# Hybrid block (scan, two expert networks, attention): work around the scan's chunk boundaries and two shared chunks of the expert network are placed elsewhere

## Chip, cores, metric

The kernel runs on one core of a Trainium2 chip. The metric is the device time of one execution in microseconds, the median over runs. The profile is of one execution.

## What is computed

The input x is 8 x 256 x 128 in float32, 2048 rows of 128. Four layers follow each other, each added to x and each ahead of it normalised by row:

```python
x = x + ssm(layernorm(x))      # selective scan, 256 inner channels, 16 states
x = x + ffn(layernorm(x))      # router, shared network, 8 experts of 128 -> 512 -> 128, 2 per row
x = x + attention(layernorm(x))
x = x + ffn(layernorm(x))      # the same weights again
```

The scan's core, for each channel d and state n:

```python
h = h * exp(A * dt_t) + xc_t * B_t * dt_t
y_t = sum_n(h * C_t)
y = (y + xc * D) * silu(z)
out = residual + y @ W_out.T
```

The feed-forward layer:

```python
out = silu(xf @ Ws1 + bs1) @ Ws2 + bs2                 # shared, all rows
for e in range(8):
    h = silu(xf @ We1[e] + be1[e]) @ We2[e] + be2[e]
    out = out + w[:, None] * h                         # w is 0 but for two experts of a row
```

## The kernel before

Each engine has its own queue, written out by hand; semaphores order them. The 2048 rows are handled as four chunks of 512 columns (`NCH = 4`, `CT = 4` tiles of 128 rows in each).

**The scan.** Channels lie on the partitions, in two halves h. A loop over `NG2 = 32` pairs g of states (`NP = 8` pairs m = 0 to 7 for each chunk c) does four scans u per pair, two states by two halves. For each pair: TensorE spreads the row of B over the partitions (`spread_b`) and the rows of C (`spread_c`), and turns the inputs of the second state (`turn_in`). ScalarE makes the decays (L1449), copies C out (L1456) and scales inputs (L1474). VectorE makes the inputs of the first state (`inputs`, L1613) and runs the scans (L1625). GpSimd multiplies each scan's result by C (L1323), and TensorE adds the products over the states with an identity (`sum_state`, L1832) in banks 4 and 5. Four buffers of results (`hst`) go round: scan k + 4 waits for sum k.

At a chunk's end the sums must be read before banks 4 and 5 take the next chunk's. VectorE does that in `gate_y` (L1632: sums plus xc * D, one instruction for each half), which stands behind all four scans of pair m = 0 of the next chunk and the inputs of pair m = 1. TensorE's first sum of the new chunk waits for it. GpSimd multiplies by silu(z) (L1329), behind its products of m = 0; TensorE projects with W_out (`project_y`, L1839, eight matmuls in bank 7) between the second and the third sum of m = 0; VectorE adds the residual (`residual`, L1644) at the end of m = 1. GpSimd also makes step sizes (`step_size`, L1297) and step inputs (`step_input`, L1302) of the next chunk, one in each of the pairs m = 1 to 4. `turn_dtx` turns those inputs at m = 5 and 6, also through bank 7.

**The feed-forward layer** is run twice (k = 0 and 1). Ahead of it rows are turned, routed and given slots, sorted by expert. The shared network goes by chunk c: `shared1` (L693, four matmuls of 512 columns, for blocks b of the 512 hidden values), an activation on ScalarE (L410), `shared2` (L702, sixteen matmuls of 128 columns), and `add_shared` on VectorE (L571). Before the stream of experts VectorE compares 32 lane masks (L565), TensorE sums them into slots (`slots`, L736), VectorE makes the row index from these (L582), and GpSimd starts the gathers (L457) with it; a further chain on VectorE gives the experts' numbers and copies the first weights (L608).

The stream itself has `NB = 39` items of up to 128 rows and one expert each. TensorE's order in item n: turn gathered rows n + 2, first layer of n + 1 (`layer1`, L763), second layer of n (`layer2`, L772). VectorE copies weights (L608) and adds results (L615, L619), ScalarE does the activations (L422), and GpSimd scatters finished rows (L463) and gathers new ones. After the last scatter SP reads the results back and VectorE combines them (L667).

The shared chunks 0 and 1 are done ahead of the slots. `shared1(2)` stands between `shared2(1)` and the slots, `shared2(2)` behind the slots, and its addition behind item 8. `shared1(3)` is laid over items 12 to 15, one block in each, and `shared2(3)` and its addition stand behind the last item.

A float32 matmul leaves two records in the trace, so a layer of an item, four matmuls, is 8 records.

Of the kernel before, what the change touches and what calls it, by code (L numbers as in the profile page):

```python
# [10 lines left out]
ALU = mybir.AluOpType  # L11
# [4 lines left out]
def hybrid_block_kernel(nc, t, out):  # L16
# [18 lines left out]
    with ExitStack() as ctx:  # L35
# [74 lines left out]
        LAST = 3 * WR  # L110
# [266 lines left out]
        def sum_bank(c):  # L377
            return bank[(4, 5, 7, 6)[c]]
# [9 lines left out]
        def shared_bank(c, b):  # L388
            return bank[b if c < NCH - 1 else 6 + b % 2][:]

        def ffn_scalar(a, k, ln):
# [39 lines left out]
            for b in range(NI):  # L431
                shared(2, b)
# [3 lines left out]
            for n in range(NB):  # L436
                if n + 2 < NQ:
                    x_out(n + 2)
                if n + 1 < NB:
                    hidden(n + 1)  # L440
                if LAST <= n < LAST + NI:
                    shared(NCH - 1, n - LAST)
# [54 lines left out]
        def ffn_vector(v, k, ln):  # L497
# [136 lines left out]
            for n in range(NB):  # L634
# [3 lines left out]
                if n == 2 * WR:  # L638
                    add_shared(2)

# [10 lines left out]
            add_shared(3)  # L651
# [25 lines left out]
        def ffn_tensor(pe, k):  # L677
# [7 lines left out]
            def shared1(c, bs=range(NI)):  # L685
                for b in bs:
                    if c == NCH - 1 and b == 1:
                        pe.wait_ge(f["x"], NCH - 1 + k * RUN["x"])
                    if c == NCH - 1 and b >= 2:
                        pe.wait_ge(f["h"], c * NI + b - 1 + k * RUN["h"])  # L690
                    elif 0 < c < NCH - 1:
                        pe.wait_ge(f["h"], (c - 1) * NI + b + 1 + k * RUN["h"])
# [3 lines left out]
            def shared2(c):  # L696
                pe.wait_ge(f["h"], c * NI + NI + k * RUN["h"])
                if c == NCH - 1:
                    pe.wait_ge(f["tr_i"], (k + 1) * RUN["tr_i"])
                for n in range(CT):  # L700
# [4 lines left out]
                last.then_inc(f["l2"], 1)  # L705
# [36 lines left out]
            shared1(2)  # L742
            for r in range(4):
                slots(r)
            shared2(2)

            def turn(n):
# [3 lines left out]
                else:  # L751
                    pe.wait_ge(f["h"], (NCH - 1) * NI + k * RUN["h"])
# [31 lines left out]
            for n in range(NB):  # L784
# [6 lines left out]
                layer2(n)  # L791
                if LAST <= n < LAST + NI:
                    shared1(NCH - 1, (n - LAST,))
            shared2(3)
# [450 lines left out]
        def _(pool):  # L1245
# [58 lines left out]

            for h in range(2):
# [5 lines left out]
            for g in range(NG2):  # L1311
                c, m = g // NP + 1, g % NP
                if c == 1 and m in (1, 3):
                    step_input(c, m // 2)
                if 1 < c < NCH and m in (1, 2):
                    step_size(c, m - 1)
                if 1 < c < NCH and m in (3, 4):
                    step_input(c, m - 3)
                for u in range(4):
# [4 lines left out]

# [599 lines left out]
```

## Time and profile before

| what | value |
|---|---|
| median of 3 runs | 753.0 us (752.35 to 753.09) |
| profiled execution | 745.3 us, its span 743.5 us |
| TensorE busy | 647.6 us, 87% of the span |
| VectorE busy | 540.6 us, 73% |
| ScalarE busy | 483.7 us, 65% |
| GpSimd busy | 399.7 us, 54% |
| mean granted clock of TensorE | 0.942 |

The scan's pairs run from 65 to 274 us of the span, the first feed-forward layer from 274 to 409, attention to about 606, the second feed-forward layer to the end. Busy shares are means over these stages; the limit of each has to be read from its own rows.

### The profile page before, as it was taken

What the parts mean: (1) busy time and instruction counts of PE and PEld (TensorE: products, weight loads), DVE (VectorE), ACT (ScalarE), POOL (GpSimd) and SP (SyncE); (2) the same over time, 40 slices, a digit from 0 to 9 for tenths busy, and PEclk for the clock granted to TensorE, in tenths of its full rate; (3) what the DMA queues carried; (4) which work ended last, traced back from release to release, by engine and by line L of the source; (5) the groups of instructions that cost most, each with busy time, mean ns of one, the idle gap of its engine ahead of it and who ended that gap; (6) DMA issues with size and microseconds to landing.
All of it is one profiled execution on the core that took longest, in us unless ns stands there. A gap on an engine that the chain in (4) does not pass through costs nothing.

```text
span 743.5 us, 14374 instructions
## 1 busy us (share of the span) xinstructions
PE 647.6 (87%) x4493; PEld 457.7 (62%) x4493; DVE 540.6 (73%) x1289; ACT 483.7 (65%) x1219; POOL 399.7 (54%) x390
## 2 busy tenths in 40 slices
PE   4898997898898968999994798999999959899990
PEld 2356454454444425789994566666666646798990
DVE  5985997997997994855554688777777856754555
ACT  6778995896895866267663466766566554367660
POOL 3926998997996872277772121112221002477760
PEclk9995999999998999999998599999999989999996
DMA  6900000000000002011114000000000011111115
GB/s 160 277 1 0 1 2 0 0 2 1 0 0 2 1 5 110 4 55 52 50 52 135 1 1 1 2 1 2 1 2 1 2 48 67 30 54 49 54 45 173
DMA packets 24851, 26.85 MB, mean 36 GB/s; under 512 B 5605, under 2 KB 17434, under 8 KB 24778
## 3 DMA queue, kind: packets, MB, share of 16 engines
q1 hardware_dynamic: 20458, 17.29, 7.6%
q0 software_dynamic: 4320, 8.64, 3.9%
q8 instruction: 39, 0.64, 0.4%
q14 instruction: 34, 0.28, 0.1%
HBM read 16.48 MB, written 9.44 MB: 35 GB/s over the span
## 4 chain that ended last, share of the span: by engine, by line
PE 51%; DVE 12%; DMA 2%; ACT 2%; issue 2%; POOL 1%; DVEq 0%; SPq 0%; POOLq 0%
PE banks L763 10%; PE banks L772 9%; PE banks L1103 7%; PE banks L1136 3%; PE banks L1832 3%; PE banks L1117 3%; PE banks L1108 3%; PE banks L693 2%; PE banks L702 2%; DMA arena<-results 2%; DVE X L667 1%; DVE conv L1625 1%; DVE st_six L281 1%; PE banks L1124 1%; DVE arena L940 1%
## 5 line engine op out<-in xcount | busy, mean ns | idle before, releaser
L1323 POOL TENSOR_TENSOR conv<-conv,bcr 128x512 f32<-128x512 f32 x128 | 160.0, 1271 | 28.7 <-DVE conv L1625 27.3
L1625 DVE TENSOR_TENSOR_SCAN conv<-decay,banks 128x512 f32<-128x512 f32 x128 | 149.3, 1204 | 16.7 <-PE banks L1832 9.3
L1832 PE MATMUL banks<-conv,ident 128*128 128x512 f32 x256 | 140.6, 632 | 15.3 <-DVE xnT L1632 11.0
L863 ACT ACTIVATE arena<-banks,ngm 128x128 f32<-128x128 f32 (+1 forms) x256 | 86.6, 422 | 69.4 <-DVE ngm L933 69.4
L422 ACT ACTIVATE conv<-banks,arena 128x128 f32<-128x128 f32 x240 | 68.5, 369 | 35.8 <-PE banks L763 35.1
L1033 POOL TENSOR_SCALAR arena<-arena,own 128x256 f32<-128x256 f32 x28 | 25.3, 920 | 111.0 <-ACT arena L889 111.0
L1449 ACT ACTIVATE decay<-arena,Am 128x510 f32<-128x510 f32 x128 | 84.8, 713 | 0.0
L772 PE MATMUL banks<-we,conv 128*128 (+1 forms) x624 | 82.8, 276 | 0.8 <-ACT conv L422 0.7
L457 POOL DMA_INDIRECT arena<-rows_x,trow x64 | 63.4, 991 | 33.2 <-issue 16.1
L463 POOL DMA_INDIRECT results<-arena,trow x64 | 66.0, 1031 | 23.1 <-issue 14.6
L772 PEld LDWEIGHTS banks<-we,conv 128*128 128x128 f32 x624 | 75.9, 192 | 1.4 <-ACT conv L422 1.4
L1832 PEld LDWEIGHTS banks<-conv,ident 128*128 128x128 f32 x256 | 43.8, 196 | 46.6 <-POOL conv L1323 28.1
L763 PE MATMUL banks<-arena 128*128 (+1 forms) x480 | 65.2, 280 | 1.8 <-DVE arena L608 1.8
L1103 PE MATMUL banks<-arena 32*128 32x128 f32 (+1 forms) x512 | 62.4, 364 | 2.5 <-DVE arena L926 2.5
L763 PEld LDWEIGHTS banks<-arena 128*128 128x128 f32 x480 | 59.9, 196 | 4.0 <-DVE arena L608 2.1
L1456 ACT ACTIVATE bcr<-banks 128x512 f32<-128x512 f32 x64 | 37.7, 588 | 36.3 <-PE banks L1803 35.8
L619 DVE SCALAR_TENSOR_TENSOR arena<-banks,rows_in,arena 128x128 f32 (+1 forms) x78 | 27.4, 351 | 41.0 <-PE banks L772 40.5
L932 DVE TENSOR_REDUCE ngm<-banks 128x2 f32<-128x256 f32 x64 | 27.1, 423 | 39.4 <-PE banks L1108 39.4
L1474 ACT ACTIVATE xpad<-D,BT 128x256 f32<-128x256 f32 x128 | 54.3, 500 | 0.0
L1823 PEld LDWEIGHTS banks<-ident,xpad 128*128 128x128 f32 x256 | 32.3, 144 | 31.1 <-issue 27.0
L1613 DVE TENSOR_TENSOR banks<-banks,arena 128x512 f32<-128x512 f32 x64 | 43.4, 678 | 2.4 <-PE banks L1795 2.1
L1103 PEld LDWEIGHTS banks<-arena 32*128 32x128 f32 x512 | 35.5, 195 | 15.3 <-issue 12.1
(255 smaller groups left out, 1253.6 us busy)
## 6 DMA issues: line engine op xcount, KB each, us to landing
rows_x<-D SPq DMA_DIRECT2D x16, 256.0 KB, 2.3
arena<-results SPq DMA_DIRECT2D x8, 512.0 KB, 6.8
we<-in_L_ffn_We SPq DMA_DIRECT2D x1, 2048.0 KB
we<-in_L_ffn_We SPq DMA_DIRECT2D x8, 256.0 KB
X<-in_L_attn_a_x SPq DMA_DIRECT2D x4, 256.0 KB, 3.9
arena<-rows_x,trow POOLq DMA_INDIRECT x64, 2.5
results<-arena,trow POOLq DMA_INDIRECT x64
out<-X SPq DMA_DIRECT2D x4, 256.0 KB, 2.3
```

The source lines that it names most:

```text
L422: last = nc.scalar.activation(hbT[:, n % WR, b, :], bank[2 + n % 2][:, b * P:(b + 1) * P], ACT.Silu, bias=wst[n % WR][:, FI + b:FI + b + 1])
L457: nc.gpsimd.indirect_dma_start(xrow[:, u, :], None, rows_x[k], bass.IndirectOffsetOnAxis(ap=trow[:, n:n + 1], axis=0))\
L463: nc.gpsimd.indirect_dma_start(results, bass.IndirectOffsetOnAxis(ap=trow[:, n:n + 1], axis=0), yall[:, tile(n)], None, bounds_check=2 * T ...
L763: last = nc.tensor.matmul(bank[2 + n % 2][:, b * P:(b + 1) * P], wst[n % WR][:, b * P:(b + 1) * P], xall[:, tile_of(at_expert[n], n)], sta ...
L772: last = nc.tensor.matmul(bank[4 + n % 2][:, 0:C], hbT[:, n % WR, b, :], flat[:, expert(at_expert[n], W1 + b * C, C)], start=(b == 0), sto ...
L863: last = nc.scalar.activation(PR[:, t % 2, j, at:at + kw], score_bank(t, j)[:, at:at + kw], ACT.Exp, bias=ngm[:, t % 2, h, qt, w:w + 1])
L1103: nc.tensor.matmul(score_bank(t, j)[:, P * qt:P * qt + P * (qt + 1)], qm[r, b % 2, g, qt * P:(qt + 1) * P], kT[r, b % 2, 0:P * (qt + 1)], ...
L1323: nc.gpsimd.tensor_tensor(hst[:, u, :], hst[:, u, :], Csb[:, i % 2, :], ALU.mult).then_inc(m3_hc, 1)
L1449: nc.scalar.activation(decay[:, u, :, 1:S], dt_[:, h, cols(c)].rearrange("p (b t) -> p b t", b=BPC)[:, :, 1:S], ACT.Exp, scale=Am[:, h, n: ...
L1474: last = nc.scalar.activation(bdx[:, g % 2, q, :], dtxT[:, c % 2, q, :], ACT.Copy, scale=BT[:, c * CT + q, n:n + 1])
L1625: nc.vector.tensor_tensor_scan(hst[:, u, :], decay[:, u, :, :].rearrange("p b t -> p (b t)"), src[:], 0.0, ALU.mult, ALU.add).then_inc(m3_ ...
L1832: nc.tensor.matmul(bank[4 + h][:], ident[:], hst[:, u, :], start=(m == 0 and u < 2), stop=(m == NP - 1 and u >= 2)).then_inc(m3_ns, 1)
```

## The change

In the scan: `gate_y` of the previous chunk is split by half, the first behind scan 1 and the second behind scan 2 of pair m = 0. GpSimd's gate products (now `gated`) move to the start of pairs m = 1 and 2, the projection is split into two halves at m = 2 and 3, the residual moves to m = 4, and the step sizes of chunks 2 and 3 move to earlier pairs.

In the feed-forward layer: `shared1(2)` is laid over items 2 to 5 and `shared2(2)` over items 7 to 10, a quarter in each; `shared1(3)` over items 18 to 21 and `shared2(3)` over items 23 to 26. All their first layers use bank 6, both second layers bank 7. The additions stand behind items 12 and 28.

```diff
--- before.py
+++ after.py
@@ -107,7 +107,7 @@
 
         NQ = 2 * T // P
         NB, UB, WR, AHEAD = NQ + NE - 1, 16, 4, 3
-        LAST = 3 * WR
+        MID, LAST = 2, 18
         EW = FI + NI + NI * C + C
         w1 = sb("w1", [P, FI])
         w2 = sb("w2", [P, NI, C])
@@ -375,7 +375,7 @@
         X_AT, Z_AT = (0, 4, 6, 10), (2, 8, 12, 14)
 
         def sum_bank(c):
-            return bank[(4, 5, 7, 6)[c]]
+            return bank[(4, 5, 7, 7)[c]]
 
         def rows_known(engine, k, c):
             if k == 0:
@@ -386,7 +386,7 @@
                 engine.wait_ge(FS["sv"], c // 2 + 1)
 
         def shared_bank(c, b):
-            return bank[b if c < NCH - 1 else 6 + b % 2][:]
+            return bank[b if c < 2 else 6][:]
 
         def ffn_scalar(a, k, ln):
             f = FS
@@ -428,8 +428,6 @@
                     shared(c, b)
             a.wait_ge(f["nx"], 2 + k * RUN["nx"])
             nc.scalar.activation(inb_id[:, :, 0, :], inb, ACT.Copy, scale=p32[:, 0:1]).then_inc(f["nx"], 1)
-            for b in range(NI):
-                shared(2, b)
             x_out(0)
             x_out(1)
             hidden(0)
@@ -438,8 +436,10 @@
                     x_out(n + 2)
                 if n + 1 < NB:
                     hidden(n + 1)
+                if MID <= n < MID + NI:
+                    shared(2, n - MID)
                 if LAST <= n < LAST + NI:
-                    shared(NCH - 1, n - LAST)
+                    shared(3, n - LAST)
             a.wait_ge(f["ge"], 1 + k * RUN["ge"])
             nc.scalar.activation(gex[:], gex[:], ACT.Exp).then_inc(f["ga"], 1)
             a.wait_ge(f["ge"], 2 + k * RUN["ge"])
@@ -635,8 +635,10 @@
                 result(n)
                 if n + WR - 1 < NB:
                     weights(n + WR - 1)
-                if n == 2 * WR:
+                if n == MID + NI + CT + 2:
                     add_shared(2)
+                if n == LAST + NI + CT + 2:
+                    add_shared(3)
 
             v.wait_ge(f["ga"], 2 + k * RUN["ga"])
             then(nc.vector.tensor_reduce(gsum[:], gex[:], AX_X, ALU.add))
@@ -648,7 +650,6 @@
             then(nc.vector.reciprocal(wk[:, 3, :], wk[:, 2, :]))
             then(nc.vector.tensor_tensor(wk[:, 2, :], wk[:, 3, :], wk[:, 1, :], ALU.mult))
 
-            add_shared(3)
             assert g[0] == (k + 1) * RUN["g"], g[0] - k * RUN["g"]
             for c in range(NCH if k else 2):
                 combine(v, k, c, 0)
@@ -683,26 +684,28 @@
                 last.then_inc(f["tr"], 1)
 
             def shared1(c, bs=range(NI)):
+                if c == 2 and bs[0] == 0:
+                    pe.wait_ge(f["tr_i"], (k + 1) * RUN["tr_i"])
                 for b in bs:
-                    if c == NCH - 1 and b == 1:
-                        pe.wait_ge(f["x"], NCH - 1 + k * RUN["x"])
-                    if c == NCH - 1 and b >= 2:
-                        pe.wait_ge(f["h"], c * NI + b - 1 + k * RUN["h"])
-                    elif 0 < c < NCH - 1:
-                        pe.wait_ge(f["h"], (c - 1) * NI + b + 1 + k * RUN["h"])
+                    if c >= 2:
+                        pe.wait_ge(f["h"], c * NI + b + k * RUN["h"])
+                    elif c == 1:
+                        pe.wait_ge(f["h"], b + 1 + k * RUN["h"])
                     nc.tensor.matmul(shared_bank(c, b), w1[:, b * P:(b + 1) * P], xT[:, c * CW:(c + 1) * CW],
                                      start=True, stop=True).then_inc(f["l1"], 1)
 
-            def shared2(c):
-                pe.wait_ge(f["h"], c * NI + NI + k * RUN["h"])
-                if c == NCH - 1:
-                    pe.wait_ge(f["tr_i"], (k + 1) * RUN["tr_i"])
-                for n in range(CT):
+            def shared2(c, ns=range(CT)):
+                if ns[0] == 0:
+                    pe.wait_ge(f["h"], c * NI + NI + k * RUN["h"])
+                    if c == NCH - 1:
+                        pe.wait_ge(f["x"], NCH - 1 + k * RUN["x"])
+                for n in ns:
                     for b in range(NI):
                         last = nc.tensor.matmul(sum_bank(c)[:, n * C:(n + 1) * C],
                                                 hsT[c % 2][:, b, n * P:(n + 1) * P], w2[:, b, :],
                                                 start=(b == 0), stop=(b == NI - 1))
-                last.then_inc(f["l2"], 1)
+                if ns[-1] == CT - 1:
+                    last.then_inc(f["l2"], 1)
 
             for c in range(NCH):
                 pe.wait_ge(f["xt"], c + 1 + k * RUN["xt"])
@@ -739,17 +742,15 @@
                 if r == 3:
                     last.then_inc(f["ic"], 1)
 
-            shared1(2)
             for r in range(4):
                 slots(r)
-            shared2(2)
 
             def turn(n):
                 pe.wait_ge(f[f"ld{n % UB}"], landed(k) + 16 * (n // UB + 1))
                 if n >= 2:
                     pe.wait_ge(f["bx"], n - 1 + k * RUN["bx"])
                 else:
-                    pe.wait_ge(f["h"], (NCH - 1) * NI + k * RUN["h"])
+                    pe.wait_ge(f["h"], 2 * NI + k * RUN["h"])
                 nc.tensor.transpose(bank[n % 2][:, 0:P], xrow[:, n % UB, 0:C], ident[:]).then_inc(f["bt"], 1)
 
             at_expert = {}
@@ -789,9 +790,14 @@
                 if n + 2 < NB:
                     at_expert[n + 2] = expert_of(pe, n + 2)
                 layer2(n)
+                if MID <= n < MID + NI:
+                    shared1(2, (n - MID,))
+                if MID + NI + 1 <= n < MID + NI + 1 + CT:
+                    shared2(2, (n - (MID + NI + 1),))
                 if LAST <= n < LAST + NI:
-                    shared1(NCH - 1, (n - LAST,))
-            shared2(3)
+                    shared1(3, (n - LAST,))
+                if LAST + NI + 1 <= n < LAST + NI + 1 + CT:
+                    shared2(3, (n - (LAST + NI + 1),))
 
         AS = {q: sem(f"a_{q}") for q in ("r0", "r", "t", "ta", "tv", "qm", "s", "m", "e", "o", "oe", "ot", "rd", "y",
                                          "xb")}
@@ -1302,6 +1308,10 @@
                 nc.gpsimd.tensor_tensor(dtx[:, h, cols(c)], dt_[:, h, cols(c)], xc[:, h, cols(c)], ALU.mult)\
                     .then_inc(m2_dx, 1)
 
+            def gated(c, h):
+                pool.wait_ge(m3_ya, 2 * c + h + 1 + 2)
+                nc.gpsimd.tensor_tensor(ybuf[:, h, :], ybuf[:, h, :], zs[:, h, cols(c)], ALU.mult).then_inc(m3_y, 1)
+
             for h in range(2):
                 step_size(0, h)
             for h in range(2):
@@ -1311,23 +1321,22 @@
             for g in range(NG2):
                 c, m = g // NP + 1, g % NP
                 if c == 1 and m in (1, 3):
-                    step_input(c, m // 2)
-                if 1 < c < NCH and m in (1, 2):
-                    step_size(c, m - 1)
+                    step_input(1, m // 2)
+                if c == 1 and m in (5, 7):
+                    step_size(2, m // 6)
+                if c > 1 and m in (1, 2):
+                    gated(c - 2, m - 1)
                 if 1 < c < NCH and m in (3, 4):
                     step_input(c, m - 3)
+                if c == 2 and m == 6:
+                    step_size(3, 0)
+                if c == 3 and m == 0:
+                    step_size(3, 1)
                 for u in range(4):
                     k, i = 4 * g + u, 2 * g + u // 2
                     pool.wait_ge(m3_cs, i + 1 + 2)
                     pool.wait_ge(m3_sc, k + 1 + NR)
                     nc.gpsimd.tensor_tensor(hst[:, u, :], hst[:, u, :], Csb[:, i % 2, :], ALU.mult).then_inc(m3_hc, 1)
-
-                if g and g % NP == 0:
-                    c = g // NP - 1
-                    for h in range(2):
-                        pool.wait_ge(m3_ya, 2 * c + h + 1 + 2)
-                        nc.gpsimd.tensor_tensor(ybuf[:, h, :], ybuf[:, h, :], zs[:, h, cols(c)], ALU.mult)\
-                            .then_inc(m3_y, 1)
 
             pool.wait_ge(st_tab, 16 * 7)
             nc.gpsimd.tensor_scalar(p32[:], dest[:, 0:1], -1.0, 32.0, ALU.add, ALU.mult).then_inc(st_p32, 1)
@@ -1625,9 +1634,9 @@
                 nc.vector.tensor_tensor_scan(hst[:, u, :], decay[:, u, :, :].rearrange("p b t -> p (b t)"), src[:],
                                              0.0, ALU.mult, ALU.add).then_inc(m3_sc, 1)
 
-            def gate_y(c):
-
-                for h in range(2):
+            def gate_y(c, hs=range(2)):
+
+                for h in hs:
                     v.wait_ge(m3_ns, (c + 1) * 2 * NS - 1 + h + NR)
                     nc.vector.scalar_tensor_tensor(out=ybuf[:, h, :], in0=xc[:, h, cols(c)], scalar=Dv[:, h:h + 1],
                                                    in1=bank[4 + h][:], op0=ALU.mult, op1=ALU.add).then_inc(m3_ya, 1)
@@ -1652,15 +1661,17 @@
                 c, m = g // NP, g % NP
                 scan(g, 0)
                 scan(g, 1)
+                if c and m == 0:
+                    gate_y(c - 1, (0,))
                 scan(g, 2)
+                if c and m == 0:
+                    gate_y(c - 1, (1,))
                 if g + 1 < NG2:
                     inputs(g + 1, 0)
                 scan(g, 3)
                 if g + 1 < NG2:
                     inputs(g + 1, 1)
-                if c and m == 0:
-                    gate_y(c - 1)
-                if c and m == 1:
+                if c and m == 4:
                     residual(c - 1)
             v.wait_ge(m3_x, NCH - 1)
             for c in range(NCH - 1):
@@ -1832,13 +1843,14 @@
                 nc.tensor.matmul(bank[4 + h][:], ident[:], hst[:, u, :], start=(m == 0 and u < 2),
                                  stop=(m == NP - 1 and u >= 2)).then_inc(m3_ns, 1)
 
-            def project_y(c):
+            def project_y(c, ns=range(CT)):
                 pe.wait_ge(m3_y, 2 * c + 2)
-                for n in range(CT):
+                for n in ns:
                     for h in range(2):
                         last = nc.tensor.matmul(bank[7][:, n * C:(n + 1) * C], ybuf[:, h, n * P:(n + 1) * P],
                                                 wboT[:, 2 + h, :], start=(h == 0), stop=(h == 1))
-                last.then_inc(m3_o, 1)
+                if ns[-1] == CT - 1:
+                    last.then_inc(m3_o, 1)
 
             spread_b(0)
             spread_c(0)
@@ -1856,8 +1868,8 @@
                 if more:
                     spread_c(2 * g + 2)
                 sum_state(g, 1)
-                if c and m == 0:
-                    project_y(c - 1)
+                if c and m in (2, 3):
+                    project_y(c - 1, (2 * m - 4, 2 * m - 3))
                 if c < NCH - 1 and m in (5, 6):
                     turn_dtx(c + 1, m - 5)
                 if more:
```

## Rows read from the trace of the kernel before

**Rows 1.** The page, part 1: engine, busy us (share of the span) x instructions.
```profile
PE 647.6 (87%) x4493; PEld 457.7 (62%) x4493; DVE 540.6 (73%) x1289; ACT 483.7 (65%) x1219; POOL 399.7 (54%) x390
```

**Rows 2.** Timeline, VectorE at the first chunk boundary: start us, us, what, idle before.
```profile
108.71 3.43 DVE L1625 TENSOR_TENSOR_SCAN conv<-decay,banks 128x512 f32<-128x512 f32 x3
...
114.35 3.43 DVE L1625 TENSOR_TENSOR_SCAN conv<-decay,banks 128x512 f32<-128x512 f32 x3
...
119.99 1.40 DVE L1632 SCALAR_TENSOR_TENSOR xnT<-arena,Dv,banks 128x512 f32<-128x512 f32 x2
...
127.83 1.22 DVE L1625 TENSOR_TENSOR_SCAN conv<-decay,banks 128x512 f32<-128x512 f32 x1 [2.50 <-PE banks L1832]
...
131.82 0.68 DVE L1644 TENSOR_TENSOR X<-banks,X 128x512 f32<-128x512 f32 x1
...
132.41 3.43 DVE L1625 TENSOR_TENSOR_SCAN conv<-decay,banks 128x512 f32<-128x512 f32 x3
...
266.27 4.54 DVE L1625 TENSOR_TENSOR_SCAN conv<-decay,banks 128x512 f32<-128x512 f32 x4
```

**Rows 3.** Windows: stretch, busy us (x instructions) by engine, granted clock, DMA share, GB/s.
```profile
84.45:112.64 28.19, 27.25 (x105) 13.51 (x104) 28.19 (x31) 26.69 (x54) 26.14 (x22) 1.00 0.00 1
...
119.90:126.00 6.10, 5.21 (x19) 3.48 (x20) 3.93 (x5) 1.81 (x3) 6.10 (x6) 0.72 0.00 0
...
321.00:345.00 24.00, 24.00 (x214) 23.76 (x213) 14.02 (x39) 16.66 (x64) 18.52 (x19) 1.00 0.19 54
...
643.00:648.00 5.00, 4.15 (x22) 4.03 (x22) 2.78 (x8) 1.78 (x7) 3.78 (x5) 0.66 0.19 52
```

**Rows 4.** Timeline, TensorE at the same boundary.
```profile
115.53 1.02 PE L1832 MATMUL banks<-conv,ident 128*128 128x512 f32 x2
...
120.78 1.13 PE L1832 MATMUL banks<-conv,ident 128*128 128x512 f32 x2 [3.66 <-DVE xnT L1632]
```

**Rows 5.** Chain that ended last, in the first network's stream: start us, us, what.
```profile
340.93 0.89 PE banks L763 x8
...
342.82 0.89 PE banks L763 x8
...
345.58 0.89 PE banks L763 x8
...
348.34 0.89 PE banks L763 x8
```

**Rows 6.** Timeline, chunk 1 of the scan, where GpSimd falls behind.
```profile
146.30 9.98 POOL L1323 TENSOR_TENSOR conv<-conv,bcr 128x512 f32<-128x512 f32 x8
...
147.63 1.12 PE L1832 MATMUL banks<-conv,ident 128*128 128x512 f32 x2 [0.76 <-POOL conv L1323]
...
153.05 0.70 DVE L1613 TENSOR_TENSOR banks<-banks,arena 128x512 f32<-128x512 f32 x1 [0.28 <-PE banks L1795]
```

**Rows 7.** Timeline, ahead of the first network's stream.
```profile
303.93 7.00 DVE L565 TENSOR_SCALAR arena<-lanes_b,lane 128x128 bf16<-128x128 bf16 x32
...
306.85 3.60 PE L693 MATMUL banks<-SQ,w 128*128 128x512 f32 x8
...
310.29 1.75 PE L736 MATMUL banks<-arena 128*128 128x32 bf16 x64
...
311.89 3.82 PE L702 MATMUL banks<-w,decay 128*128 128x128 f32 x32
...
312.15 0.19 DVE L582 TENSOR_SCALAR trow<-banks 128x32 uint32<-128x32 f32 x1 [0.79 <-PE banks L736]
...
318.31 1.16 PE L763 MATMUL banks<-arena 128*128 128x128 f32 x8 [0.91 <-DVE arena L608]
```

**Rows 8.** Timeline, behind the first network's stream.
```profile
396.10 3.74 PE L702 MATMUL banks<-w,xpad 128*128 128x128 f32 x32
...
404.99 2.19 DVE L667 SCALAR_TENSOR_TENSOR X<-arena,wk,X 128x128 f32<-128x128 f32 x8 [4.35 <-DMA arena<-results]
```

**Rows 9.** Timeline, first expert item of the second network.
```profile
643.98 2.03 PE L763 MATMUL banks<-arena 128*128 128x128 f32 x8 [0.85 <-DVE arena L608]
```

## Prediction

> **What bounds the kernel now.** I read the totals of the page first: TensorE is busy 87% of the span [rows 1]. That share doesn't price this change, because it touches two stages with different limits. So I read the scan as VectorE's rows in order of time, the feed-forward stage as the chain of waits, and then the queues around the places where work is moved.
>
> In the scan VectorE sets the pace. A pair of states takes 5.64 us (scan 0 of one pair at 108.71, of the next at 114.35), with no idle time on VectorE [rows 2]. The other engines follow closely: in the windows answer, over 28.19 us of five steady pairs, TensorE is busy 27.25 us, ScalarE 26.69 and GpSimd 26.14 [rows 3]. At a chunk boundary the rhythm breaks. The reader is to see a wait that is handed on: TensorE stands still 3.66 us until the gates that begin at 119.99 have read the sums [rows 2, 4]; then VectorE waits in turn, the longest time 2.50 us ahead of scan 2 of the following pair, and the pair after that begins at 132.41 [rows 2]. From 114.35 to 132.41 are two pairs, 18.06 us, where steady pace gives 11.28: 6.8 us over for one boundary.
>
> In the feed-forward stage TensorE sets the pace, and with nothing to spare. From 321 to 345 us it is busy 24.00 of 24.00 us, its weight load 23.76 [rows 3]. An item is two groups of 8 records at 0.89 us and a transposition: 1.89 us from 340.93 to 342.82. Where an item carries one matmul of a shared chunk it takes 2.76 us, from 345.58 to 348.34 [rows 5]: a matmul put into this stream costs its full 0.87 us.
>
> **The scan's boundaries.** Before, from the start of pair 8 (114.35) to that of pair 31 (266.27) are 151.92 us for 23 pairs; 23 x 5.64 = 129.7, so 22.2 us are lost [rows 2]. After, TensorE's first sum of the new chunk is released by a gate that runs after scan 1 instead of after scan 3 and the next inputs. Is what the gate needs there? In the pair that begins at 114.35, scan 1 ends near 116.6 and scan 2 near 117.8 [rows 2], and the last sum of the old chunk, which only the second gate needs, runs from 115.53 to 116.55 [rows 4]. So I cost the early read at no wait. What stays is the work itself on VectorE: two gates 1.40 us, of which successive starts take about 1.34, and the residual from 131.82 to 132.41, 0.59 [rows 2]. That is 1.93, by three boundaries 5.8 us.
>
> What comes in its place: the moved products on GpSimd and the projection on TensorE, in pairs that have little room. Four products take 9.98/8 x 4 = 4.99 us on GpSimd [rows 6], so it has 0.65 us of slack in a pair, and each added product (1.25 us) puts it behind by 0.6. In chunk 1 and 2 four pairs in a row (m = 1 to 4) carry one: two gate products, then two step inputs. The kernel before had step sizes and inputs at the same four places, the first of them hidden in the stall, so three counted. By the fourth pair TensorE waited 0.76 us for GpSimd and VectorE then waited 0.28 us for TensorE [rows 6]; the pair's period grew by 0.4. So the buffers absorb about 1.3 us. With four in a row GpSimd is 2.4 us behind. The projection adds to that: 16 records in m = 0 before, 8 in each of m = 2 and 3 after, at 0.89 us per 8 [rows 5], while TensorE is already busy 97% [rows 3]. Both engines exceed the pace in the same pairs, so the delays overlap rather than add: I take 1.5 us in each of chunks 1 and 2. Chunk 3 has only the gate products and the projection: 0.8 us. Together 3.8, bounded by 0.8 (what the kernel before shows in its two chunks) and 8 (both in full). Moving step sizes to m = 5 and 7 of chunk 0, m = 6 of chunk 1 and m = 0 of chunk 2 costs nothing: each lies alone among pairs with slack; without that slack it would be 0.6 each. The residual at m = 4 is ready, its projection being a pair earlier, and the later transpositions into the same bank stand behind it. No DMA is moved and SP's queue is untouched.
>
> Gain in the scan: 22.2 - 5.8 - 3.8 = **12.6 us**; ends 15.6 and 8.4.
>
> **The shared chunks.** Here three pieces of TensorE work leave places where they are hidden now and enter the stream. (1) First layer of chunk 2: 306.85 to 310.29, 3.44 us, runs while VectorE builds its 32 lane masks until 310.93, which the last group of slots needs anyhow [rows 7]. (2) Second layer of chunk 2: from 311.89, 32 records at 0.89 per 8, 3.57 us, under the routing arithmetic that ends with the first expert's weights just before 318.31 [rows 7]. (3) Second layer of chunk 3: from 396.10, another 3.57 us, under the scatter and the read-back that VectorE waits for until 404.99 [rows 8]. The first layer of chunk 3 was in the stream before and only moves from items 12 to 15 to items 18 to 21. So the stream grows by 3.44 + 3.57 + 3.57 = **10.6 us per network, 21.2 us** for the two (the second shows the same pattern, 325.7 us later at its lane masks). VectorE's additions and ScalarE's activations there stay hidden: in the windows of the stream they are busy 14.0 and 16.7 of 24 us [rows 3]; one shared activation per item fits in what remains. The single bank 6 makes a matmul wait for the activation of the previous item, an item earlier, so nothing. If that cover were gone it would be 0.7 us per item.
>
> What comes back at the start: slots no longer queue behind piece (1). They ended with the row index at 312.15; the masks end at 310.93, and a quarter of the 1.75 us of slots must follow, about 0.4, plus the hand-over. So 0.4 us earlier per network, 0.8 in all; bounds 0 and 0.6 each [rows 7].
>
> What may be lost: the clock. In the second network, TensorE's light stretch before the stream was followed by a granted clock of 0.66 from 643 to 648 [rows 3], and its first 8 records took 2.03 us against 1.16 in the first network [rows 7, 9]. Until the end of two such groups I take 1.2 us more, between the 0.87 of the first group and twice that. With pieces (1) and (2) gone the light stretch grows from 2.6 us (315.7 to 318.31) to about 6 [rows 7], and at the boundary 3.66 us of idleness was followed by a clock of 0.72 [rows 3, 4]. So I expect 1.2 GHz at both starts: 1.2 us for the first network, nothing new for the second; bounds 0 and 4. The Trainium skill, page TensorE: Matmul & The Clock Gate, section HAM oscillation, says that gaps between bursts send the array back to the low clock, and that the loop should keep it fed; it speaks for the scan's part and against emptying the time ahead of the stream. By that rule both networks start slow, which is the 1.2 us taken; by the first network's row alone it would be zero.
>
> **Sum.** -12.6 + 21.2 - 0.8 + 1.2 = +9.0 us. The profiled execution takes 745.3 us with a span of 743.5, and should become about 754.3 with a span of 752.5. The median of the runs shown is 753.0, 7.7 above the profiled one; the difference is carried over: **762.0 us**.
>
> **The rivals.** The measurement tells about 0.2%, 1.5 us, from no change.
>
> Main case, 0.58: 759 to 765.5.
>
> Boundary work saturates GpSimd and TensorE (0.15): the delays add to 8 us or more, the gain is 6 to 8.4, and the time 766 to 769. For it: 97% busy TensorE in steady pairs. Against: the buffers absorbed three added products for 0.4 us.
>
> Clock lower for longer ahead of both streams (0.10): up to 4 us instead of 1.2, 764 to 766. For it the 0.66; against it that the stream fills TensorE at once.
>
> Boundaries nearly free (0.06): 15.6 us gained, with the early index 0.6 each; 753 + 21.2 - 15.6 - 1.2 = 757.4.
>
> On the other side (0.08): the stream takes in what is put into it. If the items' pace were set by the turn from TensorE to ScalarE and back, shared matmuls would fill the turn. At full absorption the time is 753 - 12.6 - 0.8 = 739.6. It decides from the point where less than 6.3 us of the 10.6 per network show. Against it: full TensorE and 0.87 us for every matmul already there [rows 3, 5]. Half-way between lies no measurable change (0.03), where 6 us per network show.
>
> The range of 757 to 768 leaves out the absorbing cases and the top of the saturated one. Faster 0.08, within 0.2% 0.03, slower 0.89.
>
> **What would show it.** Steady pairs still at 5.64 us; the two pairs after a boundary near 13 to 15 us instead of 18.06, with no 3.66 us wait on the gates; small waits on GpSimd's products or on the spread of B in pairs 2 to 5 of a chunk. In the stream, sixteen items of 2.76 us instead of four, and 77.8 + 10.6 us from its first matmul to the end of the last item, where 318.31 to 396.10 stand now [rows 7, 8]; after it, no matmuls of the shared part under the read-back. A granted clock of 0.5 just ahead of both streams. I am wrong if the stream's items with a shared matmul take less than 2.5 us, if the row index comes much earlier than 0.6 us, or if the boundaries keep their wait in another place, for instance a gate that waits for the last sum of the old chunk.

## Result: 1.6% slower, and the profile after

The changed kernel takes 763.8 us (median of 6 runs, 761.7 to 767.4) against 752.8 (6 runs); the ratio is 1.0161, 95% interval 1.0113 to 1.0209, so 9 to 16 us more. The forecast was 762.0. The two profiled executions differ more, by 16.3 us of span, where 9.0 were forecast: the one of before (745.3 us) lies below all six of the runs compared, while that of the changed kernel (761.7 us) is its fastest. So the two traces show where time goes, and the runs show how much of it the change is worth.

Lines moved: the scan is L1634 here (L1625 before), the gate L1641, TensorE's sums L1843, its projection L1850, the gate product on GpSimd L1313, the layers of an item L764 and L773, the shared layers L694 and L704, the slots L739.

The head of the page of the changed kernel:

```profile
span 759.8 us, 14361 instructions
## 1 busy us (share of the span) xinstructions
PE 651.0 (86%) x4480; PEld 459.2 (60%) x4493; DVE 539.8 (71%) x1289; ACT 486.4 (64%) x1219; POOL 397.8 (52%) x390
```

TensorE's busy time hardly moves (647.6 in [rows 1]): the work is the same, its place is not. VectorE in the changed kernel at the first boundary, start us, us, what, idle before it:

```profile
114.97 2.32 DVE L1634 TENSOR_TENSOR_SCAN conv<-decay,banks 128x512 f32<-128x512 f32 x2
...
117.21 0.72 DVE L1641 SCALAR_TENSOR_TENSOR xnT<-arena,Dv,banks 128x512 f32<-128x512 f32 x1
...
117.85 1.22 DVE L1634 TENSOR_TENSOR_SCAN conv<-decay,banks 128x512 f32<-128x512 f32 x1
...
118.98 0.73 DVE L1641 SCALAR_TENSOR_TENSOR xnT<-arena,Dv,banks 128x512 f32<-128x512 f32 x1
...
121.93 3.44 DVE L1634 TENSOR_TENSOR_SCAN conv<-decay,banks 128x512 f32<-128x512 f32 x3
...
127.56 3.44 DVE L1634 TENSOR_TENSOR_SCAN conv<-decay,banks 128x512 f32<-128x512 f32 x3
...
133.20 2.33 DVE L1634 TENSOR_TENSOR_SCAN conv<-decay,banks 128x512 f32<-128x512 f32 x2
...
136.14 1.22 DVE L1634 TENSOR_TENSOR_SCAN conv<-decay,banks 128x512 f32<-128x512 f32 x1 [0.61 <-PE banks L1843]
...
140.13 3.43 DVE L1634 TENSOR_TENSOR_SCAN conv<-decay,banks 128x512 f32<-128x512 f32 x3
...
255.87 4.54 DVE L1634 TENSOR_TENSOR_SCAN conv<-decay,banks 128x512 f32<-128x512 f32 x4
```

The gates run without a wait on VectorE, the two pairs take 6.96 + 5.63 us (18.06 in [rows 2]), and a loss appears in pair 3 of the chunk: 133.20 to 140.13, 6.93 us instead of 5.64. From pair 8 to pair 31 are 140.9 us (151.9 in [rows 2]). TensorE's granted clock over these pairs is 1.00, where the kernel before has 0.96: the low clock that followed each stall ([rows 3] for the first) is gone. TensorE at the same place:

```profile
119.76 1.12 PE L1843 MATMUL banks<-conv,ident 128*128 128x512 f32 x2 [0.43 <-DVE xnT L1641]
...
131.50 1.12 PE L1843 MATMUL banks<-conv,ident 128*128 128x512 f32 x2 [0.77 <-POOL conv L1339]
...
133.70 1.05 PE L1850 MATMUL banks<-wboT,xnT 128*128 128x128 f32 x8
```

0.43 us for the gate is left of 3.66 [rows 4]; a wait of 0.77 us for GpSimd's products comes ahead of the projection's first half. The changed kernel ahead of the first stream, in it, and at the start and end of the second:

```profile
298.61 0.55 PE L739 MATMUL banks<-arena 128*128 128x32 bf16 x16 [0.15 <-DVE arena L565]
...
302.42 0.59 PE L739 MATMUL banks<-arena 128*128 128x32 bf16 x16 [0.74 <-DVE arena L565]
...
303.13 0.19 DVE L582 TENSOR_SCALAR trow<-banks 128x32 uint32<-128x32 f32 x1 [0.33 <-PE banks L739]
...
309.31 2.07 PE L764 MATMUL banks<-arena 128*128 128x128 f32 x8 [0.67 <-DVE arena L608]
...
328.81 1.06 PE L764 MATMUL banks<-arena 128*128 x8
329.70 1.06 PE L773 MATMUL banks<-we,conv 128*128 x8
330.60 1.06 PE L704 MATMUL banks<-w,decay 128*128 128x128 f32 x8
331.49 0.27 PE L754 MATMUL banks<-ident,arena 128*128 128x128 f32 x1
331.60 1.06 PE L764 MATMUL banks<-arena 128*128 x8
...
397.87 1.16 PE L773 MATMUL banks<-we,conv 128*128 128x128 f32 x8 [0.34 <-ACT conv L422]
...
648.93 2.07 PE L764 MATMUL banks<-arena 128*128 128x128 f32 x8 [0.67 <-DVE arena L608]
...
738.22 1.16 PE L773 MATMUL banks<-we,conv 128*128 128x128 f32 x8 [0.34 <-ACT conv L422]
```

An item with a quarter of a second layer takes 2.79 us (328.81 to 331.60), nothing of it absorbed. Windows of the changed kernel: stretch, busy us of TensorE, its weight load, VectorE, ScalarE and GpSimd, granted clock, DMA share, GB/s:

```profile
302.60:312.80 10.20, 4.83 (x34) 4.16 (x31) 7.39 (x21) 1.86 (x7) 6.82 (x7) 0.50 0.15 40
309.30:397.90 88.60, 88.25 (x727) 83.81 (x727) 42.70 (x120) 55.94 (x195) 58.21 (x58) 0.98 0.15 45
643.90:654.10 10.20, 6.09 (x26) 5.54 (x27) 6.23 (x18) 3.00 (x11) 7.76 (x9) 0.50 0.16 45
407.70:436.00 28.30, 20.18 (x100) 12.94 (x102) 18.31 (x59) 11.14 (x30) 3.43 (x6) 0.50 0.12 44
```

Around the start of both streams TensorE stands at 1.2 GHz for 10.2 us: of the first stream that covers 3.5 us (309.31 to 312.8), of the second 5.2 (648.93 to 654.1). The 16.3 us by stage, from the first row of one stage to the first of the next in both traces:

| stage | before | after | difference |
|---|---|---|---|
| to the first network's last normalised rows | 285.1 | 274.7 | -10.4 |
| to its first item | 33.3 | 34.7 | +1.4 |
| its stream, to the last second layer | 76.8 | 88.6 | +11.8 |
| read-back and attention | 213.5 | 215.8 | +2.3 |
| to the second network's first item | 35.4 | 35.3 | -0.1 |
| its stream | 77.8 | 89.3 | +11.5 |
| to the end | 21.8 | 21.6 | -0.2 |

### The profile page after: what moved, and what is told of

The parts are those of the page before. It is cut to its first block, busy times and chain, and to the rows that moved or that the text cites. A ratio compares the mean times of both kernels' runs of the same rounds, so it can differ in the third digit from the quotient of the medians.

```text
span 759.8 us, 14361 instructions
## 1 busy us (share of the span) xinstructions
PE 651.0 (86%) x4480; PEld 459.2 (60%) x4493; DVE 539.8 (71%) x1289; ACT 486.4 (64%) x1219; POOL 397.8 (52%) x390
## 4 chain that ended last, share of the span: by engine, by line
PE 63%; DVE 18%; ACT 6%; issue 5%; POOL 4%; DMA 3%; DVEq 0%; another core or an unknown queue 0%; SPq 0%; POOLq 0%; ACTq 0%
PE banks L764 10%; PE banks L773 9%; PE banks L1843 9%; PE banks L1109 7%; PE banks L1142 3%; POOL conv L1339 3%; DVE conv L1634 3%; PE banks L1123 3%; PE banks L1114 3%; PE banks L694 2%; PE banks L1834 2%; PE banks L704 2%; PE banks L1742 2%; DVE arena L565 2%; DMA arena<-results 2%
## 5 line engine op out<-in xcount | busy, mean ns | idle before, releaser
L1634 DVE TENSOR_TENSOR_SCAN conv<-decay,banks 128x512 f32<-128x512 f32 x128 | 149.3, 1204 | 5.5 <-PE banks L1834 3.6
L1843 PE MATMUL banks<-conv,ident 128*128 128x512 f32 x256 | 137.1, 618 | 10.2 <-POOL conv L1339 7.9
L773 PE MATMUL banks<-we,conv 128*128 (+1 forms) x624 | 83.4, 277 | 0.7 <-ACT conv L422 0.7
L773 PEld LDWEIGHTS banks<-we,conv 128*128 128x128 f32 x624 | 76.7, 194 | 1.1 <-ACT conv L422 1.1
L1843 PEld LDWEIGHTS banks<-conv,ident 128*128 128x128 f32 x256 | 41.9, 190 | 44.6 <-POOL conv L1339 35.1
L764 PE MATMUL banks<-arena 128*128 (+1 forms) x480 | 67.2, 285 | 1.3 <-DVE arena L608 1.3
L764 PEld LDWEIGHTS banks<-arena 128*128 128x128 f32 x480 | 61.6, 201 | 5.4 <-issue 3.5
```

The source lines that it names most:

```text
L764: last = nc.tensor.matmul(bank[2 + n % 2][:, b * P:(b + 1) * P], wst[n % WR][:, b * P:(b + 1) * P], xall[:, tile_of(at_expert[n], n)], sta ...
L773: last = nc.tensor.matmul(bank[4 + n % 2][:, 0:C], hbT[:, n % WR, b, :], flat[:, expert(at_expert[n], W1 + b * C, C)], start=(b == 0), sto ...
L1634: nc.vector.tensor_tensor_scan(hst[:, u, :], decay[:, u, :, :].rearrange("p b t -> p (b t)"), src[:], 0.0, ALU.mult, ALU.add).then_inc(m3_ ...
L1843: nc.tensor.matmul(bank[4 + h][:], ident[:], hst[:, u, :], start=(m == 0 and u < 2), stop=(m == NP - 1 and u >= 2)).then_inc(m3_ns, 1)
```

## The experiments

| kernel | median us | ratio to the kernel before |
|---|---|---|
| scan_only | 741.1 | 0.9859 (0.9823 to 0.9895) |
| ffn_only | 775.7 | 1.0314 (1.0274 to 1.0353) |
| after_tail | 756.5 | 1.0052 (1.0024 to 1.0079) |
| after_fill | 760.3 | 1.0116 (1.0073 to 1.0158) |
| gate_only | 756.4 | 1.0056 (1.0027 to 1.0085) |
| spread_only | 751.1 | 0.9953 (0.9917 to 0.9989) |
| scan_thin | 743.9 | 0.9894 (0.9845 to 0.9944) |
| spaced | 739.0 | 0.983 (0.9793 to 0.9868) |
| early_chunk | 734.5 | 0.9785 (0.9741 to 0.9829) |
| early_again | 737.3 | 0.9809 (0.9771 to 0.9847) |

**The two halves.** Each half of the diff alone, the other as before.

> Only the scan's part of the change. Theory (the two parts add): pair 8 to pair 31 takes 141 us as in the changed kernel against 151.9, both feed-forward layers are as before, and the time is 10 to 12 us below the kernel before. Rival (the scan's gain is given back downstream, because the end of the scan meets TensorE's clock at a worse point): the pairs are as short, but the first feed-forward layer and attention together are 3 us or more longer, and the time is at most 7 us below.

> Only the feed-forward part. Theory (matmuls moved from under VectorE's arithmetic and the read-back into a full TensorE stream cost all they take): 10.6 us per network in the stream, less 0.4 at its start, plus what a low clock at its start costs, so 20 to 24 us above the kernel before, some 775 us. Rival (the stream absorbs part): under 15 us above.

Measured: 1.41% faster (10.6 us) and 3.14% slower (23.6 us). They add: 13.0 us, inside the whole change's 9 to 16. The pairs of scan_only take 140.9 us like those of the changed kernel, and its first stream is back at 76.6 us (312.37 to 388.99). The rival of a gain given back allowed 7 us at most and falls. In scan_only's trace the stretch from the first stream's end to the second network's first item is 2.4 us longer than before (250.1 us against 247.7), but so it is in gate_only, which gains nothing in the scan: that difference is not the price of the gain.

**One piece of the three put back.** The second layer of chunk 3 stands behind the last item again, and its addition with it (VectorE's edit is not shown):

```diff
-                if LAST + NI + 1 <= n < LAST + NI + 1 + CT:
-                    shared2(3, (n - (LAST + NI + 1),))
+            shared2(3)
```

> The changed kernel with only the second layer of chunk 3 put back behind the last item. Theory: it hides under the scatter and the read-back again, 3.57 us per network less, 7.1 us below the changed kernel, about 4 above the one before. Rival (the changed kernel's loss comes mainly from the lower clock): within 2 us of the changed kernel.

Measured: 756.5 us, 7.3 below the changed kernel. TensorE and VectorE in its trace, behind the first network's stream:

```profile
396.76 1.16 PE L772 MATMUL banks<-we,conv 128*128 128x128 f32 x8 [0.34 <-ACT conv L422]
...
397.76 3.74 PE L703 MATMUL banks<-w,xpad 128*128 128x128 f32 x32
...
401.60 0.69 DVE L571 TENSOR_TENSOR X<-banks,X 128x512 f32<-128x512 f32 x1 [1.04 <-PE banks L703]
...
406.86 2.19 DVE L667 SCALAR_TENSOR_TENSOR X<-arena,wk,X 128x128 f32<-128x128 f32 x8 [4.57 <-DMA arena<-results]
```

The last item's second layer begins at 396.76 and the addition at 401.60, and the read-back is awaited until 406.86, 10.1 us after 396.76, against 9.9 in the kernel before and in the changed one. The piece costs at most 0.2 us there. The rival, that the clock is the main loss, falls.

**The clock ahead of the stream.** Matmuls whose results nothing uses stand where the two pieces of chunk 2 stood (`filler(4)`, its definition not shown, is four float32 matmuls of 512 columns into bank 3):

```diff
+            filler(4)
             for r in range(4):
                 slots(r)
+            filler(4)
```

> The changed kernel with four idle matmuls of 512 columns ahead of the slots and four behind them, into a bank that is overwritten later; they compute nothing that is used. They stand where the first and second layer of chunk 2 stood before. Theory (the light stretch ahead of the stream is what brings TensorE to 1.2 GHz): the first item's 8 records take 1.16 us instead of 2.07, the stream is 77 + 10.6 us long, 1.2 us less per network and up to 1.5 more where the low clock lay longer; minus 0.4 for the slots coming later: 1 to 4 us below the changed kernel. Rival (the clock does not matter): at or above the changed kernel.

Measured: 760.3 us, 3.5 below the changed kernel's median; the intervals of the two ratios overlap. TensorE in after_fill, at both first items:

```profile
311.74 1.16 PE L771 MATMUL banks<-arena 128*128 128x128 f32 x8 [0.95 <-DVE arena L608]
...
647.78 1.95 PE L771 MATMUL banks<-arena 128*128 128x128 f32 x8 [0.92 <-DVE arena L608]
```

More work on TensorE, at no loss: its clock in the window from 299 to 315 is 1.00. Over the whole span all six runs of after_fill have a higher clock (0.936 to 0.943) than any of the changed kernel (0.922 to 0.929). The second network starts slow in spite of it, as in the kernel before [rows 9]. All three kernels that have both pieces moved and no filler (changed, ffn_only, after_tail) begin both streams with 2.07 or 2.08 us. With the pieces in place the start is not always fast: scan_only and gate_only have 1.16 us in both networks, spread_only 2.08 and 1.80. So one trace of after_fill doesn't show that the filler gave the fast first start. From the first lane mask to the last item's second layer its trace is 0.7 and 0.3 us shorter than the changed kernel's in the two networks, so 1 us in all; the rest of the 3.5 us is not explained there.

**The scan's part taken apart.** First the gates alone (the old call, behind scan 3 and the next inputs, is gone):

```diff
                 scan(g, 1)
+                if c and m == 0:
+                    gate_y(c - 1, (0,))
                 scan(g, 2)
+                if c and m == 0:
+                    gate_y(c - 1, (1,))
```

> The kernel before with the two gates alone moved behind scans 1 and 2 of pair 0. The gate products, the projection and the residual stay at their old places. Theory (the early read pays only with the projection moved): TensorE's 3.66 us wait on the gates goes, but its projection then waits for the gate products behind GpSimd's four products of that pair, and two pairs at a boundary take 16 to 18 us instead of 18.06; 0 to 4 us in all. Rival (the gates alone were the stall): two pairs near 13.2 us, most of the scan's 11 us.

Measured: slower than before, 0.56%. The pairs 8 and 9 take 6.95 + 13.55 us. gate_only at the boundary, three engines:

```profile
125.00 1.27 POOL L1323 TENSOR_TENSOR conv<-conv,bcr 128x512 f32<-128x512 f32 x1 [1.10 <-DVE conv L1625]
...
126.23 2.48 POOL L1329 TENSOR_TENSOR xnT<-xnT,arena 128x512 f32<-128x512 f32 x2
...
128.76 3.78 PE L1841 MATMUL banks<-wboT,xnT 128*128 128x128 f32 x16 [4.45 <-POOL xnT L1329]
...
134.32 1.22 DVE L1625 TENSOR_TENSOR_SCAN conv<-decay,banks 128x512 f32<-128x512 f32 x1 [6.64 <-PE banks L1834]
```

The wait moves on: TensorE stands 4.45 us before its projection, for gate products behind GpSimd's own product of scan 3, which VectorE now does later; the projection then runs at the low clock for 3.78 us, and VectorE waits 6.64. The expectation of 16 to 18 us for two pairs was missed, with 20.5: it had left the delayed scan and the clock out. The rival, that the gates alone were the stall, falls too. Then the rest without the early gates:

```diff
-                if c and m == 0:
-                    gate_y(c - 1, (0,))
                 scan(g, 2)
-                if c and m == 0:
-                    gate_y(c - 1, (1,))
...
+                if c and m == 0:
+                    gate_y(c - 1)
                 if c and m == 4:
```

> The scan's part with the gates left late, behind scan 3 and the next inputs. Theory: TensorE's wait of some 3.7 us for the gates stays at each boundary, the projection and the gate products leave it; two pairs at a boundary take 14 to 16 us, then 1.3 us are lost at pair 3 as in the changed kernel; 3 to 7 us below the kernel before. Rival: the same 11 us as both together.

Measured: 0.47% faster, 3.5 us; two pairs take 15.7 us and pair 3 6.41, so 0.8 us are lost there and not the expected 1.3. TensorE's wait for the gates is still there, with 3.25 us. So +4.2 and -3.5 us alone, -10.6 together: each edit uncovers the wait that the other removes.

**What the loss in pair 3 is.** The projection one tile in pair 2, one in 3, two in 4:

```diff
                 if c and m in (2, 3):
-                    project_y(c - 1, (2 * m - 4, 2 * m - 3))
+                    project_y(c - 1, (m - 2,))
+                if c and m == 4:
+                    project_y(c - 1, (2, 3))
```

> The scan's part with the projection as one tile in pair 2, one in pair 3, two in pair 4 instead of two in 2 and two in 3. Theory (TensorE's projection is what delays pair 3 by 1.28 us in all three chunks, since chunk 3 has no step inputs on GpSimd and shows it too): pair 3 near 5.64 us, up to 1.3 us per chunk back, 1.5 to 3.8 us below scan_only's 741. Rival (GpSimd's four added products are the cause): pair 3 as long as before, no gain.

Measured: no gain. Pair 3 falls from 6.93 to 6.46 us, by one tile of 0.45, and not to 5.64; but pair 4 grows from 6.75 to 8.09, and the 23 pairs take 142.3 us. VectorE in scan_thin shows why:

```profile
151.00 0.69 DVE L1647 TENSOR_TENSOR X<-banks,X 128x512 f32<-128x512 f32 x1 [1.25 <-PE banks L1844]
```

The residual stands in pair 4 too and reads the projection's bank. It now waits 1.25 us for the two tiles that were moved there (1.16 and 0.23 in the next chunks); in the changed kernel it waited for nothing. The edit brought a wait of its own, and its result decides neither for the theory nor for its rival. Next, GpSimd's added products apart, on top of early_chunk (below), and the projection one pair later (step sizes of chunk 3 at pairs 5 and 7, not shown; the residual stays in pair 4):

```diff
-                if c > 1 and m in (1, 2):
-                    gated(c - 2, m - 1)
-                if 1 < c < NCH and m in (3, 4):
-                    step_input(c, m - 3)
+                if c > 1 and m in (1, 3):
+                    gated(c - 2, m // 2)
+                if 1 < c < NCH and m in (0, 4):
+                    step_input(c, m // 4)
...
-                if c and m in (2, 3):
-                    project_y(c - 1, (2 * m - 4, 2 * m - 3))
+                if c and m in (3, 4):
+                    project_y(c - 1, (2 * m - 6, 2 * m - 5))
```

> early_chunk with GpSimd's added products spaced: gate products at pairs 1 and 3, step inputs of chunks 2 and 3 at pairs 0 and 4, step sizes of chunk 3 at pairs 5 and 7, and the projection at pairs 3 and 4. Theory (GpSimd's lag over pairs 1 and 2 uses up the slack, so that the projection's 0.89 us then shows in full): pair 3 near 5.7 us, pair 4 up to 7.5 with the residual in it, 1 us per chunk back in all, 2 to 3 us below early_chunk. Rival (the projection's TensorE time alone is the loss, wherever it lies): pair 4 takes over pair 3's 1.28, no gain.

Measured: pair 3 is at 5.64, as the theory said, and pair 4 at 7.89 (7.53 in chunk 3), as the rival said; 140.0 us for the 23 pairs against 140.9, and no gain in the runs (739.0 against 737.3). VectorE in spaced, in pair 4:

```profile
148.35 0.69 DVE L1640 TENSOR_TENSOR X<-banks,X 128x512 f32<-128x512 f32 x1 [0.77 <-PE banks L1837]
```

The residual waits here as well, 0.77, 0.73 and 0.42 us in the three chunks. In chunk 3, where there are no step inputs, pairs 3 and 4 lose 1.5 us beyond the residual's own time in the changed kernel, 1.2 in scan_thin and 1.3 in spaced, and the latter two hold 0.2 and 0.4 of that wait. The projection's 16 records are 1.78 us of TensorE's time, so part of it shows in all three orders. How much of that is its lasting price is open, because both experiments moved it up to the residual; a run with the residual one pair later would tell, and there is none here.

**A better version.** The scan's part kept, the feed-forward layer as before, and the first layer of chunk 3 moved out of the stream into the time ahead of it:

```diff
+            for b in range(NI):
+                shared(3, b)
...
+            shared1(3)
             shared2(2)
...
                 layer2(n)
-                if LAST <= n < LAST + NI:
-                    shared1(NCH - 1, (n - LAST,))
```

> The scan's new part, the feed-forward layer of the kernel before, and in addition the first layer of chunk 3 taken out of items 12 to 15 and put behind the slots, in banks 0 to 3, ahead of the second layer of chunk 2. Theory: 3.44 us leave the stream, the pieces behind the slots then last until about 1 us after the first weights are there, so 2.4 us gained per network, some 16 us below the kernel before, near 737. Rival (ScalarE's activations or the turns of the first items come late behind them): the stream starts 3.4 us later and nothing is gained beyond the scan's 11.

> early_chunk once more, beside spaced on the same chip. It should repeat its 734.5 us within 3 us, 16 to 19 us below the kernel before.

Measured: 2.15% and 1.91% faster than the kernel before. early_again repeats the 734.5 us of early_chunk with 737.3, within the 3 us; it lies 15.6 us below the kernel before by the medians, just short of the expected 16 to 19. TensorE and VectorE in early_chunk ahead of the stream:

```profile
303.32 3.68 PE L689 MATMUL banks<-SQ,w 128*128 128x512 f32 x8
...
306.84 3.73 PE L698 MATMUL banks<-w,decay 128*128 128x128 f32 x32
...
309.27 0.43 DVE L608 COPY arena<-we 128x516 f32<-128x516 f32 x1 [0.96 <-DVE sum L600]
...
310.41 0.38 PE L750 MATMUL banks<-ident,arena 128*128 128x128 f32 x2
...
311.14 1.13 PE L760 MATMUL banks<-arena 128*128 128x128 f32 x8 [0.35 <-ACT arena L415]
```

The stream starts 1.4 us later than the weights would let it, and lasts 73.2 us (311.14 to 384.37) instead of 76.8. From the first lane mask to the last item's second layer each network takes 89 us, where scan_only takes 91: 2.0 us per network come from the moved piece (2.4 were expected), and most of the gain is the scan's 10.6. The interval of early_again overlaps that of scan_only, so the runs alone don't set the two clearly apart.

## Why the prediction came out right, and where it was off

The forecast of +9.0 us compares with 11.0 by the medians and 12.1 by the ratio. The two terms that were short, 1.6 us for the boundaries and 0.9 for the second stream's start, make up most of that: with them the sum is +11.5. The profiled execution, forecast at 754.3 us, took 761.7; a further 4 us of that miss lie before the first stream and in attention, and are no part of the change (below).

**Three hidden pieces enter a full stream, 10.6 us per network: right.** The first stream grew by 11.8 and the second by 11.5 us, of which 1.2 and about 0.9 stand at the low-clock start. ffn_only shows the sum alone, after_tail one piece of it.

**Index earlier by 0.4 us: right.** From the end of the masks to the index it was 1.2 us and is 0.8.

**1.2 GHz at both starts, 1.2 us for the first network and none for the second: short.** The start came as forecast, but the second network lost about 0.9 us as well, since the low clock reached 5.2 us into its stream, and 3.5 before. In front of the first stream 1.8 us went to a low clock over the router's and the first shared matmuls (L694, four records in 2.90 us where they took 1.91), which the step did not have; attention had 2.3 more with a clock of 0.50 over its first 28 us, where the kernel before had 0.57. Both are one execution's values. scan_only, without either moved piece, has 0.50 in attention too, and it and gate_only are as long there as the changed kernel, while after_fill is not (247.5 us). From pair 31 of the scan to the first item the changed kernel takes 53.4 us, the kernel before 52.0, and spread_only, whose feed-forward layer is that of before, 53.9. So both belong to the spread between executions.

**The boundaries' gain of 12.6 us: mechanism right, one term mis-sized.** The gates cost VectorE no wait and the work left is 5.8 us. Part of the 22.2 us that the step counted as a stall was the low clock behind it, and went with it. The term for what comes in its place was 3.8 us; it is 5.4, in the three chunks 2.2, 1.8 and 1.5. The step took GpSimd's four products as the main delay and chunk 3 as light. In the trace pair 3 costs 1.28 us in all three chunks, also in chunk 3 where GpSimd has no step inputs; pair 4 adds 0.5, 0.5 and 0.2 beyond the residual, so some 0.3 of it goes with the step inputs. The step size at m = 6 of chunk 1 was costed at nothing. Pair 7 of that chunk takes 6.03 us, 0.4 over, while chunk 2, which has none there, and spaced, which has them at m = 5 and 7, have 5.64: one product in that place was not free. The gain is 11.0 us over these pairs, and 10.6 in the runs.

**The rivals.** A stream that absorbs: excluded, 2.79 us for an item with a quarter of a second layer. A saturated boundary of 8 us or more: not reached, but the direction was its.

## What to carry to other kernels

Before spreading work over a loop, look at whether the loop's engine has any idle time in it: work under another engine's arithmetic or under a transfer cost next to nothing here, and the same work in a full stream costs all it takes. Where a stall passes through several queues, price the edits together: two that cost or gain little alone gave 10.6 us as a pair. The gap ahead of a full stream is worth filling: it gave 2.0 us per network in the better version. And when work is moved, look at what reads its result: in two experiments the residual then waited for it.

## What the hardware showed unexpectedly

TensorE's clock fell ahead of the stream although it had work up to that moment: behind a full stretch that ended near 298.5 us came four groups of slots of 0.55 to 0.59 us, 1.2 to 1.3 us apart, and the granted clock was 0.50 from 302.6 us, within the last group, to 312.8. Only behind that group came the pause of 4.62 us until the first turns. The Trainium skill, page TensorE: Matmul & The Clock Gate, section Why this matters for your kernels, advises against idle gaps between matmul bursts. The trace agrees in direction, with shorter gaps: here they were 0.66 to 0.74 us long, and the clock fell all the same. In after_fill, with eight matmuls of 512 columns around the slots, the granted clock over the same stretch (299 to 315 us) was 1.00.
